# A spiking layer on one core: the first six steps reordered, slab 0 loaded by two queues, the last slab stored in four transfers

### What is the reference?

```python
xn = group_norm(x)                     # 4 groups of 2 batches each, per time step
inp = xn @ W_lif + b_lif
for t in range(32):                    # per token and feature
    mem = mem + (inp[t] - mem) / 2
    sp[t] = mem > 1
    mem = mem * (1 - sp[t])
out = x + (xn * (1 - sp)) @ W_rec + b_rec
```

### What does the change do?

SyncE loads the first half of slab 0 and ScalarE's queue the second. GpSimd makes the lo parts of rows 0 and 1 of the second weight and VectorE those of rows 2 and 3. TensorE's statistics products of slab 2 stand later among the products of slab 1. ScalarE's total of slab 4 stands ahead of the hi parts of slab 3, and its squares of slab 5 between the two hi parts of slab 4. An output of slab 0 on VectorE stands ahead of a lo part of slab 2. The last slab is stored row block by row block, each when its output is there.

```diff
--- before.py
+++ after.py
@@ -93,6 +93,7 @@
         nat_loaded = [sem(f"nat_loaded{i}") for i in range(SLOTS)]
         out_stored = [sem(f"out_stored{i}") for i in range(SLOTS)]
         first_loaded = [sem(f"first_loaded{i}") for i in range(2)]
+        last_stored = sem("last_stored")
         w_lif_loaded = sem("w_lif_loaded")
         w_rec_loaded = sem("w_rec_loaded")
         b_lif_loaded = sem("b_lif_loaded")
@@ -200,6 +201,11 @@
                 load_nat(0, q)
 
             def store(b, q):
+                if not has(b, q, 1):
+                    for j in range(TPP):
+                        sp.wait_ge(out_ready, (b + q) * TPP + j + 1)
+                        sp.dma_start(out_nat[b + q, :, j], nat_ring[q % SLOTS][:, j, :]).then_inc(last_stored, 16)
+                    return
                 sp.wait_ge(out_ready, (b + q + 1) * TPP)
                 sp.dma_start(out_nat[b + q], nat_ring[q % SLOTS][:]).then_inc(out_stored[q % SLOTS], 16)
 
@@ -236,11 +242,8 @@
                     sp.dma_start(nat_ring[g][h * QUAD:(h + 1) * QUAD].rearrange("p j d -> p (j d)").rearrange("p (m f) -> p m f", m=M),
                                  mem_blk[g, h]).then_inc(mem_loaded[g], 16)
 
-            for part in range(2):
-                rows = slice(part * M // 2, (part + 1) * M // 2)
-                for h in range(Q):
-                    sp.dma_start(blk_ring[0][h * QUAD:(h + 1) * QUAD, rows],
-                                 x_blk[0, h][:, rows]).then_inc(first_loaded[part], 16)
+            for h in range(Q):
+                sp.dma_start(blk_ring[0][h * QUAD:(h + 1) * QUAD, :M // 2], x_blk[0, h][:, :M // 2]).then_inc(first_loaded[0], 16)
             for h in range(Q):
                 sp.dma_start(raw_w_lif[h * QUAD:(h + 1) * QUAD], w_lif_rows[h]).then_inc(w_lif_loaded, 16)
             load_mem(0)
@@ -273,7 +276,8 @@
             for q in range(LOOP_FIRST, LAST_Q + 1):
                 step(LOOP_END, q)
             for i in range(SLOTS):
-                sp.wait_ge(out_stored[i], 16 * (S // SLOTS))
+                sp.wait_ge(out_stored[i], 16 * (S // SLOTS - (i == SLOTS - 1)))
+            sp.wait_ge(last_stored, 16 * TPP)
 
 
         @block.gpsimd
@@ -320,7 +324,7 @@
                 pool.wait_ge(wl_late_hi_ready, e - 1)
                 w_lif_lo(e)
             scales(0, 1, 1)
-            for k in range(C - 1):
+            for k in range(2):
                 pool.wait_ge(wr_hi_ready, k + 1)
                 nc.gpsimd.tensor_tensor(wr[:, 1, k, :], raw_w_rec[:, k, :], wr[:, 0, k, :].bitcast(f32),
                                         ALU.subtract).then_inc(wr_ready, 1)
@@ -472,6 +476,8 @@
                 if has(b, q, 2):
                     normalise(b, q + 2)
 
+            for h in range(Q):
+                act.dma_start(blk_ring[0][h * QUAD:(h + 1) * QUAD, M // 2:], x_blk[0, h][:, M // 2:]).then_inc(first_loaded[1], 16)
             for h in range(Q):
                 act.dma_start(b_lif_col[h * QUAD:(h + 1) * QUAD], b_lif_rows[h],
                               allow_slow_non_contiguous=True).then_inc(b_lif_loaded, 16)
@@ -518,8 +524,8 @@
             add_eps(0, 3, 1)
             normalise_half(3, 0)
             normalise_half(3, 2)
+            total(0, 4)
             hi_parts(0, 3)
-            total(0, 4)
             negate_means(0, 4, 1)
             deviations(0, 4, 1)
             add_eps(0, 4, 1)
@@ -527,9 +533,11 @@
             normalise_half(4, 0)
             normalise_half(4, 2)
             total(0, 5)
-            hi_parts(0, 4)
+            act.wait_ge(gated_ready, 3 * C)
+            hi_part(0, 4, 0)
             negate_means(0, 5, 1)
             deviations(0, 5, 1)
+            hi_part(0, 4, 2)
             add_eps(0, 5, 1)
             normalise(0, 5, 1)
             halves(0, 0)
@@ -597,7 +605,7 @@
             def transpose_mem(g):
                 dve.wait_ge(mem_loaded[g], 16 * Q)
                 if g == 2:
-                    dve.wait_ge(wr_ready, C - 1)
+                    dve.wait_ge(wr_ready, 2)
                 if g == 3:
                     dve.wait_ge(wl_ready, C)
                 blocked = nat_ring[g][:].rearrange("p j d -> p (j d)").rearrange("p (m f) -> p m f", m=M)
@@ -693,9 +701,10 @@
             transpose_mem(0)
             for e in range(C):
                 spike(0, 0, e)
-            dve.wait_ge(wr_hi_ready, C)
-            nc.vector.tensor_tensor(wr[:, 1, C - 1, :], raw_w_rec[:, C - 1, :], wr[:, 0, C - 1, :].bitcast(f32),
-                                    ALU.subtract).then_inc(wr_last_ready, 1)
+            for k in range(2, C):
+                dve.wait_ge(wr_hi_ready, k + 1)
+                nc.vector.tensor_tensor(wr[:, 1, k, :], raw_w_rec[:, k, :], wr[:, 0, k, :].bitcast(f32),
+                                        ALU.subtract).then_inc(wr_last_ready, 1)
             chunks_in_turn(1)
             transpose_mem(1)
             spike(0, 1, 0)
@@ -705,12 +714,12 @@
             spike(0, 1, 2)
             transpose_chunks(0, 2, 0)
             spike(0, 1, 3)
+            output(0, 0, 2)
             lo_part(0, 2, 0)
             transpose_chunks(0, 2, 2)
-            output(0, 0, 2)
             output(0, 0, 3)
             lo_part(0, 2, 2)
-            dve.wait_ge(wr_last_ready, 1)
+            dve.wait_ge(wr_last_ready, 2)
             transpose_mem(2)
             output(0, 1, 0)
             spike(0, 2, 0)
@@ -820,15 +829,15 @@
                         cols = slice(j * P, (j + 1) * P)
                         nc.tensor.matmul(r_ps[:, j, :], lo[:, k, cols], wr[:, 0, k, :], start=k == 0, stop=False)
                         nc.tensor.matmul(r_ps[:, j, :], hi[:, k, cols], wr[:, 0, k, :], start=False, stop=False)
-                for k in (C - 1, *range(C - 1)):
-                    if k == C - 1:
-                        pe.wait_ge(wr_last_ready, 1)
+                for k in (2, 3, 0, 1):
+                    if k >= 2:
+                        pe.wait_ge(wr_last_ready, k - 1)
                     else:
                         pe.wait_ge(wr_ready, k + 1)
                     for j in range(2):
                         cols = slice(j * P, (j + 1) * P)
-                        last = nc.tensor.matmul(r_ps[:, j, :], hi[:, k, cols], wr[:, 1, k, :], start=False, stop=k == C - 2)
-                        if k == C - 2:
+                        last = nc.tensor.matmul(r_ps[:, j, :], hi[:, k, cols], wr[:, 1, k, :], start=False, stop=k == 1)
+                        if k == 1:
                             last.then_inc(r_ready, 1)
 
             def rec_product(b, q, j):
@@ -869,13 +878,13 @@
             variances(0, 1, 1)
             first_rec_products()
             lif_product(0, 1, 0)
-            lif_product(0, 1, 1, range(0, 3))
+            lif_product(0, 1, 1)
+            lif_product(0, 1, 2, range(0, 1))
             means(0, 2, 1)
-            lif_product(0, 1, 1, range(3, C))
-            lif_product(0, 1, 2, range(0, 3))
+            lif_product(0, 1, 2, range(1, C))
+            lif_product(0, 1, 3, range(0, 2))
             variances(0, 2, 1)
-            lif_product(0, 1, 2, range(3, C))
-            lif_product(0, 1, 3)
+            lif_product(0, 1, 3, range(2, C))
             rec_product(0, 0, 2)
             rec_product(0, 0, 3)
             rec_product(0, 1, 0)
```

### What did one profiled run look like?

One profiled execution on the slowest core, in us unless ns is written; L12 is line 12 of the kernel. 1 busy time (PEld: TensorE's weight loads), 2 busy tenths in 40 slices (PEclk: granted clock), 3 DMA queues, 4 the chain that ended last, 5 costly groups with the idle time before them and its releaser, 6 DMA issues.

```text
span 2822.5 us, 37520 instructions
## 1 busy us (share of the span) xinstructions
PE 2804.8 (99%) x12356; PEld 2316.3 (82%) x12356; DVE 2283.3 (81%) x2331; ACT 1445.8 (51%) x1915; POOL 899.0 (32%) x661
## 2 busy tenths in 40 slices
PE   8999999999999999999999999999999999999999
PEld 6788888888888888888888888888888888888887
DVE  7888788888887888888878888888888887888885
ACT  5655554555455545554555455545554555555541
POOL 3423233133232331332323323323233232332331
PEclk9999999999999999999999999999999999999999
DMA  9666666765677667666666666666766666567641
GB/s 223 183 151 159 156 139 150 156 159 139 153 150 160 141 142 163 152 146 142 159 155 147 140 159 153 152 140 157 152 154 139 159 151 154 139 153 158 155 125 60
DMA packets 450475, 425.48 MB, mean 151 GB/s; under 512 B 32528, under 2 KB 318224, under 8 KB 450448
## 3 DMA queue, kind: packets, MB, share of 16 engines
q1 hardware_dynamic: 449872, 425.12, 66.2%
q10 hardware_dynamic: 576, 0.00, 0.0%
HBM read 290.72 MB, written 134.34 MB: 151 GB/s over the span
## 4 chain that ended last, share of the span: by engine, by line
PE 97%; SPq 1%; DVE 1%; DMA 0%; issue 0%; ACT 0%; POOL 0%; DVEq 0%; ACTq 0%; POOLq 0%
PE r_ps L843 16%; PE r_ps L844 16%; PE r_ps L845 16%; PE y_ps L785 16%; PE y_ps L787 16%; PE y_ps L786 16%; SPq L186 0%; DMA nat_ring<-in_x_dram 0%; SPq L236 0%; DVE xT_ps L585 0%; DVE xT L609 0%; POOL nat_ring L300 0%; SPq L242 0%; DVE state L638 0%; ACT xT L354 0%
## 5 line engine op out<-in xcount | busy, mean ns | idle before, releaser
L300 POOL TENSOR_TENSOR nat_ring<-nat_ring,b_rec_bc 128x512 f32<-128x512 f32 x512 | 830.2, 1657 | 21.2 <-DMA nat_ring<-in_x_dram 21.2
L785 PE MATMUL y_ps<-xT,wl 128*128 128x512 f32 x2048 | 798.3, 390 | 0.5 <-DVE state L638 0.5
L787 PE MATMUL y_ps<-xT,wl 128*128 128x512 f32 x2048 | 797.5, 389 | 0.0
L786 PE MATMUL y_ps<-xT,wl 128*128 128x512 f32 x2048 | 797.5, 389 | 0.0
L843 PE MATMUL r_ps<-wr,gated 128*128 128x512 f32 x2040 | 793.9, 389 | 1.6 <-DVE nat_ring L653 1.6
L845 PE MATMUL r_ps<-wr,gated 128*128 128x512 f32 x2040 | 793.6, 389 | 0.0
L844 PE MATMUL r_ps<-wr,gated 128*128 128x512 f32 x2040 | 793.6, 389 | 0.0
L354 ACT ACTIVATE xT<-xT_ps 128x1024 fp32r<-128x1024 f32 x252 | 259.3, 1029 | 924.4 <-DVE xT_ps L585 924.4
L640 DVE SCALAR_TENSOR_TENSOR gated<-state,xT 128x1024 fp32r<-128x1024 f32 x512 | 662.7, 1294 | 17.6
L291 POOL TENSOR_TENSOR rstd<-var_eps,minus_half 128x2 f32<-128x2 f32 (+1 forms) x67 | 47.0, 701 | 1827.4 <-ACT unused_stat L392 1768.8
L638 DVE TENSOR_TENSOR state<-y_ps,state 128x512 f32<-128x512 f32 x512 | 349.2, 682 | 319.1 <-PE y_ps L787 319.1
(11 more groups left out here) (61 smaller groups left out, 1044.2 us busy)
## 6 DMA issues: line engine op xcount, KB each, us to landing
nat_ring<-in_x_dram SPq DMA_DIRECT2D x128, 1024.0 KB, 8.7
out_dram<-nat_ring SPq DMA_DIRECT2D x128, 1024.0 KB, 4.4
blk_ring<-in_x_dram SPq DMA_DIRECT2D x508, 256.0 KB, 5.9
sums_all<-sums_dram SPq DMA_DIRECT2D x60, 128.0 KB, 5.2
squares_all<-squares_dram SPq DMA_DIRECT2D x60, 128.0 KB, 5.5
nat_ring<-in_L_conv_tr_mx_dram SPq DMA_DIRECT2D x16, 256.0 KB, 9.6
blk_ring<-in_x_dram SPq DMA_DIRECT2D x8, 128.0 KB, 3.5
state<-in_L_conv_W_lif_dram SPq DMA_DIRECT2D x4, 256.0 KB, 5.8
```

Of the source, the lines that this page charges most:

```text
L300: nc.gpsimd.tensor_tensor(rows, rows, b_rec_bc[:], ALU.add).then_inc(residual_ready, 1)
L785: nc.tensor.matmul(y_ps[e % 2][:], wl[:, 1, k, cols], hi[:, k, :], start=k == 0, stop=False)
L786: nc.tensor.matmul(y_ps[e % 2][:], wl[:, 0, k, cols], lo[:, k, :], start=False, stop=False)
L787: return nc.tensor.matmul(y_ps[e % 2][:], wl[:, 0, k, cols], hi[:, k, :], start=False, stop=k == C - 1)
```

### How long did it take before?

| | |
|---|---|
| median of 3 runs | 2826.6 us (2826.57 to 2827.53) |
| the profiled execution's own time | 2824.73 us |
| its span | 2822.5 us, granted clock 0.998 |
| TensorE busy | 2804.8 us, 99% of the span |
| VectorE, ScalarE, GpSimd busy | 81%, 51%, 32% |
| TensorE busy, 70 to 80 us | 8.05 us of 10 |
| TensorE busy, 80 to 100 us | 18.02 us of 20 |
| TensorE busy, 120 to 140 us | 20.00 us of 20 |
| store of a slab (1,024 KB), issue to landing | 4.4 us |
| transfer rate while a slab is stored near the end | some 380 GB/s (387, 389 and 383 in the fullest slices) |
| granted clock, 0 to 10, 10 to 20, 100 to 120 us | 0.94, 0.71, 0.91 |

### What was predicted before the run?

TensorE, running matmuls back to back from 17 us, was taken to bind, leaving gains only before that, in idle time of the first 100 us and at the end: 5.5 + 1.3 + 0.2 + 1.3 + 2.0 = 10.3 us, giving 2816.3 (2813.5 to 2819.5).

### Did it help?

New time over old: 0.9959, so close to no change.

The kernel after takes 2814.58 us (median of 5 runs, 2814.06 to 2814.74) against 2826.6 us (5 runs, 2825.89 to 2827.53) of the kernel before: a ratio of 0.9959, 95% interval 0.9948 to 0.997, 12.0 us less. The two profiled executions, 2824.73 and 2814.72 us, are 10.0 us apart and their spans, 2822.5 and 2812.8 us, 9.7 us.

A forecast was written before the change was run, and what follows sets the result against it.

The forecast's parts named there:

- waits for statistics: TensorE's two waits for ScalarE's totals (slabs 2, 4) and two for squares (2, 5) go, with restarts: 5.5 us.
- output: Slab 0's output ahead of a lo part and transpose frees TensorE; slab 1's gated tiles then bind: 1.3 of 1.6 us.
- lo parts: TensorE's 0.5 us wait for the weight's lo part mostly returns as a wait for slab 1's lo chunks: 0.2 us gained.
- start: On two queues slab 0's second half and the first weight land sooner, moving the chain to the first product: 1.3 us.
- last store: At the end, the last store carries a quarter of the bytes at about 380 GB/s: 2 us saved.
- The half clock through the first 80 products: Slower case: shifted warm-up leaves TensorE at half clock there, 18 us more, about 2834 us; slower by over 0.2% 0.02.
- The transfer engines handing back two or three microseconds: Transfer engines are full in the first 80 us, which may hand back two or three us of the gain.

### Why was the prediction right in its time, and where it was wrong?

The forecast was 2816.3 us with a range of 2813.5 to 2819.5, 10.3 us less than before; the measured time is 2814.58 us, 12.0 us less. The main cause is what it named: waits of TensorE in the first 100 us went away. The four reorderings alone (statistics products of slab 2 later, total of slab 4 and squares of slab 5 earlier, an output of slab 0 ahead of a lo part) took the kernel to 2817.66 us, 8.3 us less than the 2825.97 us of the kernel before beside it. That it came out so near has a part of luck. Of the five terms of the sum (waits for statistics 5.5, output 1.3, lo parts 0.2, start 1.3, last store 2.0 us) the lo parts and the start had the wrong sign in the profiles, together 2.95 us worse than forecast; a gain of 1.7 us from the clock was not foreseen, and the others came out 0.7 us better. That gives the 9.7 us between the profiles against the 10.3 forecast; the rest of the 12.0 us between the medians is not accounted for.

- **Waits for ScalarE's totals and squares: 5.5 us forecast, 5.8 us measured.** By the positions of the same products in both timelines they gave 1.61, 1.96 and 2.27 us. The size came from the four waits listed for TensorE, 5.0 us in all, with some 0.2 us for each restart, which is what the positions show too.
- **The output of slab 0 ahead of a lo part: 1.3 us forecast, 1.30 us measured.** A wait of 0.3 us stayed, since the output itself stood behind VectorE's gated tile of slab 1, as forecast.
- **The lo parts of the second weight two and two: a gain of 0.2 us forecast, a loss of 0.58 us by 40 us of the profile.** It was seen that slab 1's lo chunks would bind; it wasn't seen that VectorE's second lo part would delay them. The one part had taken 0.69 us; of two, the first took as long and the second 1.79 us while GpSimd ran its own. With three on GpSimd and one on VectorE again the second product of slab 1 came 0.63 us sooner, but the kernel took 2814.78 us (2813.44 to 2815.28) against 2814.58 of the whole change: in its profile TensorE waited 0.9 us for VectorE at 102 us. In time neither a gain nor a loss is shown.
- **Slab 0 on two queues: a gain of 1.3 us forecast, a loss measured.** The failing step was that the second half would land sooner because it is issued sooner, and the first weight with it. The first half landed at 8.16 us against 5.75, VectorE could round the first weight from 13.26 us against 12.73, and the first product came 0.87 us later. With one queue put back the kernel took 2813.52 us, 1.06 us less. The trace of the kernel before had a sign of it: from 4 to 6 us the transfer engines already had a busy share of 1.16, and over the first 10 us they moved 181 GB/s before and 180 after, so that the second queue brought no more bytes and only mixed the halves. By the Trainium skill, "Trainium Kernel Development and Optimization", section Key Constraints, transfers of several queues run on the same 16 engines and interleave, and issuing from several "only saves the sequencer's issue time"; the trace agrees.
- **The last slab in four stores: 2.0 us forecast, about as measured.** From the start of the last output to the end the profiles have 5.53 us with one store and 3.20 with four; with one store put back the kernel took 2816.54 us, 1.96 us more.
- **Not foreseen: the clock.** The profiled kernel before ran TensorE at 1.2 GHz from about 101.1 to 104.5 us, eight products in a row 0.39 to 0.43 us apart where they are 0.23 us apart elsewhere, which cost 1.7 us in all. It stood in the table read before the change, as a granted clock of 0.91 from 100 to 120 us, but was taken as given. It follows the wait of 1.98 us that ended at 99.77: with that wait alone taken out of the kernel before, the clock stayed at 1.00 and the kernel took 2822.69 us, 3.3 us less; with the wait alone put back into the kernel after, the clock fell to 0.50 for some 3 us again, now from 97.5 us, and it took 2817.85 us, 3.3 us more. By the Trainium skill, "TensorE: Matmul & The Clock Gate", Part 1, "the default state is throttled, and activity releases the throttle"; the trace agrees so far as the lower clock came behind idle time, but a wait of 1.95 us up to 77.72 had no fall behind it. The half clock through the first 80 products, which the forecast feared, did not come: the granted clock was 1.00 from 20 us on.
- **The transfer engines handing back two or three microseconds: not in that form.** What was handed back came through VectorE. Two of its resets of the state took 2.35 us with none of GpSimd's bias additions beside them, 2.96 us with additions beside their first 0.75 us and 4.07 us with additions beside the first 3.0 us; the additions start when the natural load of slab 3 lands. With the reorderings alone TensorE waited 1.69 us for VectorE at 101 us. In the kernel after it didn't: its product starts at 102.48, 0.14 us after VectorE's gated tile ends. Why is open. It is not that TensorE was later there: with one queue put back it stood at 92.80 us at the variance of slab 5, as early as with the reorderings alone (92.73), yet the additions began at 90.69 and not at 91.84, and there was no such wait. In the kernel after and the same kernel with one last store, which do not differ until the end, the additions began at 91.71 and 89.65, so when this load lands varies by 2 us of itself.

The pieces from the profiles sum to -0.87 - 0.58 + 1.61 + 1.30 + 1.96 + 2.27 + 1.69 + 2.33 = 9.7 us, the difference of the spans. The medians differ by 12.0 us since the profiled execution of the kernel before, 2824.73 us, is a quick one of its kind: its runs lie from 2824.04 to 2828.6 us, those of the kernel after from 2814.06 to 2814.74. Against the later runs of the kernel before, 2825.97 and 2825.89 us, the gain would be 11.4 and 11.3 us. A second fall of the clock behind another of the long waits would cost about as much as is wanted, and most runs of the kernel before have a granted clock of 0.997 or 0.998 against 0.999. But the clock and the time of its runs do not go together (0.997 from 2824.96 to 2828.6 us, 0.998 from 2824.12 to 2827.44), so this stays open.

### What carries over to other kernels?

Where one engine binds, its idle time in the prologue can be worth its full length and more: count each wait, the restart behind it, and a fall of the clock soon after it, and look for stretches of lower granted clock before taking busy time as work done. A second queue brought nothing here, where the transfer engines were full; it only took from the order in which pieces land, and the order was what let VectorE start early. Before moving work to VectorE or ahead in time, see what else it and GpSimd do at that moment: here the moved lo part took 1.79 us in place of 0.69, and a pair of resets up to 4.07 in place of 2.35.

### What did the hardware show that was not expected?

- A wait of TensorE of 1.98 us can bring a fall of the clock, and it falls behind the wait, when the engine is busy again: at about 101.1 us after a wait up to 99.77, at about 97.4 us after one up to 95.97. It need not: in the same profile of the kernel before, the wait of 1.95 us up to 77.72 was followed by 1.00, and so was one of 1.69 us up to 102.98 with the reorderings alone.
- VectorE and GpSimd take longer when both read two tiles at a time: VectorE's first lo part of the weight took 0.68 us and the second, with GpSimd on its own parts, 1.79 us; two resets took 2.35 us with none of GpSimd's bias additions beside them and 2.96 or 4.07 us with some. Four such additions took 5.22 us in the kernel before and 6.03 and 8.02 us in the kernel after. These are durations read side by side; no run took one engine's work away to see the other's.
- A kernel that is ahead at 94 us can be behind at 111: the reorderings alone were 1.35 us ahead of the kernel after at the variance of slab 5 and 0.65 us behind at the means of slabs 6 and 7.
